# Five fixed codebook jumps and a loop of single jumps, a code table copied by VectorE, and a first mask in two pieces

### What does this kernel compute?

```python
def _L0_cond_ref(x, weight, scale_log, codebook, lora_A, lora_B):
    lora_delta = lora_B @ lora_A * (LORA_ALPHA / LORA_RANK)
    cb = codebook / jnp.clip(jnp.max(jnp.abs(codebook)), 1e-08)
    scale = jnp.exp(scale_log)
    wg = (weight + lora_delta).reshape(O, I // GROUP, GROUP)   # 512 x 512, groups of 128
    normalized = wg / scale
    thresholds = (cb[:-1] + cb[1:]) * 0.5
    idx = jnp.searchsorted(thresholds, normalized, side='left')
    quantized = cb[idx]
    w = jax.lax.stop_gradient(quantized - normalized) + normalized
    w_q = (w * scale).reshape(O, I)
    return x @ (w_q + lora_delta).T
...
x = x + _L0_ffn_ref(_L0_cond_ref(x, ...), L0_ffn_weight_q4, ...)   # 4-bit weight, 512 x 512
x = x + _L1_ffn_ref(_L1_cond_ref(x, ...), W_gate, W_up, W_down)    # 1792 hidden units
```

### What does the change do?

Five jumps are fixed instead of six, and the loop does one jump per pass, with one diagonal buffer instead of two and a count of `max(jumps - 5, 1)` passes in place of `max(jumps - 5, 2) >> 1` passes of two jumps. The ring of masks is laid out anew. The code table (`jump`, `jump_hi`) is copied from PSUM by VectorE instead of ScalarE, ahead of the scaling of tile 1. The first mask is written in two pieces, one for each low tile, each with its own matmuls. The order of the work on VectorE and ScalarE behind the loop moves a little, and ScalarE splits the second block's weight (`w1`) later.

```diff
-FIXED = 6
+FIXED = 5
-RING_LOW = ((0, LOW), (1, LOW), (0, HIGH), (1, HIGH), (0, LOW), (1, LOW))
-RING_HIGH = ((0, LOW), (0, HIGH), (1, LOW), (1, HIGH), (0, HIGH), (1, LOW))
+RING_LOW = ((0, LOW), (1, LOW), (0, HIGH), (1, HIGH), (0, LOW))
+MORE_LOW, MORE_HIGH = (1, LOW), (0, HIGH)
+RING_HIGH = ((1, HIGH), (0, LOW), (1, LOW), (0, HIGH), (1, HIGH))
+MORE_MAX = CODES - 1 - FIXED
...
-        diag = sb("diag", [P, 2, 2, P], F32R)
+        diag = sb("diag", [P, 2, P], F32R)
... ScalarE
-            def diagonal(e, col, parity):
-                act.wait_ge(s["high_used"], e - 5)
-                diagonal_part(0, col, parity)
-                diagonal_part(1, col, parity)
+            def diagonal(e):
+                act.wait_ge(s["high_used"], e - 3)
+                diagonal_part(0, e)
+                diagonal_part(1, e)
...
-            act.wait_ge(s["jump_made"], 1)
-            steps = slice(CODES, 2 * CODES)
-            act.activation(jump_hi[:, :], bank[1][:, steps], ACT.Copy, scale=rpeak[:, 0:1]).then_inc(s["jump_hi_made"], 1)
-            act.activation(jump[:, steps], bank[1][:, steps], ACT.Copy, scale=rpeak[:, 0:1]).then_inc(s["jump_read"], 1)
-            act.activation(jump[:, 0:CODES], bank[1][:, 0:CODES], ACT.Copy, scale=rhalf[:, 0:1]
-                           ).then_inc(s["jump_read"], 1)
...
-            for e in (1, 2, 4):
+            for e in (1, 2):
                 fixed_part(e, 0, jump, CODES + e)
                 fixed_part(e, 1, jump_lo, e)
+            diagonal_part(0, FIXED)
+            diagonal_part(1, FIXED)
             by_scale(2)
             by_scale(3)
-            with act.Fori(0, more) as j:
-                diagonal(2 * j + 6, 2 * j + 6, 0)
-                diagonal(2 * j + 7, 2 * j + 7, 1)
             for t in range(KT):
                 lora_scaled(t)
+            with act.Fori(0, more) as j:
+                diagonal(j + (FIXED + 1))
... (then coded(0), coded(1))
-            act.wait_ge(w1_in, 16)
-            w1_high(0)
-            w1_high(1)
+            w2t_high(1)
+            act.wait_ge(s["high_used"], more + 4)
             w01_high(1)
-            w2t_high(1)
             coded(2)
... (behind x_high(1, k))
-            w1_high(2)
-            w1_high(3)
+            act.wait_ge(w1_in, 16)
+            for k in range(KT):
+                w1_high(k)
... VectorE
-            dve.tensor_scalar(njump[:, :], peak[:, :], -5.0, 2.0, ALU.add, ALU.max).then_inc(s["pairs_made"], 1)
+            dve.tensor_scalar(njump[:, :], peak[:, :], -float(FIXED), 1.0, ALU.add, ALU.max).then_inc(s["more_made"], 1)
...
+            def compare_first(t):
+                parity, place_of = RING_LOW[0]
+                dve.tensor_scalar(above[:, parity, place_of.start + t, :], q[:, t, :], jump[:, 0:1], None, ALU.is_gt
+                                  ).then_inc(s["above_first"], 1)
...
-            def compare(e, col, parity):
-                dve.wait_ge(s["low_used"], e - 1)
-                dve.tensor_scalar(above[:, parity, LOW, :], q[:, LOW, :], jump[:, bass.ds(col, 1)], None,
+            def compare_more(e):
+                parity, place_of = MORE_LOW
+                dve.wait_ge(s["low_used"], 2)
+                dve.wait_ge(s["more_low"], e - 4)
+                dve.tensor_scalar(above[:, parity, place_of, :], q[:, LOW, :], jump[:, bass.ds(e, 1)], None,
                                   ALU.is_gt).then_inc(s["above_low"], 1)
-                dve.wait_ge(s["high_used"], e - 5)
+                parity, place_of = MORE_HIGH
+                dve.wait_ge(s["low_used"], 3)
+                dve.wait_ge(s["high_used"], e - 3)
                 dve.wait_ge(s["q_made"], 3)
-                dve.tensor_scalar(above[:, parity, HIGH, :], q[:, HIGH, :], jump[:, bass.ds(col, 1)], None,
+                dve.tensor_scalar(above[:, parity, place_of, :], q[:, HIGH, :], jump[:, bass.ds(e, 1)], None,
                                   ALU.is_gt).then_inc(s["above_high"], 1)
...
             add_lora(0)
-            dve.tensor_scalar(npairs[:, :], njump[:, :], 1, None, ALU.logical_shift_right).then_inc(s["pairs_made"], 1)
             add_lora(1)
+            dve.wait_ge(s["jump_made"], 1)
+            step_cols = slice(CODES, 2 * CODES)
+            dve.tensor_scalar(jump_hi[:, :], bank[1][:, step_cols], rpeak[:, 0:1], None, ALU.mult).then_inc(s["jump_hi_made"], 1)
+            dve.tensor_scalar(jump[:, step_cols], bank[1][:, step_cols], rpeak[:, 0:1], None, ALU.mult).then_inc(s["jump_read"], 1)
+            dve.tensor_scalar(jump[:, 0:CODES], bank[1][:, 0:CODES], rhalf[:, 0:1], None, ALU.mult
+                              ).then_inc(s["jump_read"], 1)
             dve.wait_ge(s["rscale_made"], 1)
             second_scaled = scaled(1)
...
-            compare_low(0)
+            dve.wait_ge(s["q_made"], 1)
+            compare_first(0)
+            after(second_scaled)
+            compare_first(1)
             compare_low(1)
...
+            compare_low(2)
             add_lora(2)
-            compare_low(2)
             compare_low(3)
             add_lora(3)
             compare_low(4)
-            compare_low(5)
...
             with dve.Fori(0, more) as j:
-                compare(2 * j + 6, 2 * j + 6, 0)
-                compare(2 * j + 7, 2 * j + 7, 1)
+                compare_more(j + FIXED)
... (behind the loop: compare_high(0), levels(0))
+            compare_high(1)
+            compare_high(2)
             dequantised(0)
-            compare_high(1)
-            compare_high(2)
             compare_high(3)
+            compare_high(4)
             with_lora(0)
-            compare_high(4)
-            compare_high(5)
-            with_lora(1)
             levels(1)
             dequantised(1)
+            with_lora(1)
... TensorE
-            keep_warm(WARM_FILL)
+            pe.matmul(bank[0][:, :], idle[:, 0:P], idle[:, :], start=True, stop=True).then_inc(s["more_low"], 1)
+            def add_first(t):
+                pe.wait_ge(s["above_first"], t + 1)
+                parity, place_of = RING_LOW[0]
+                for part in range(2):
+                    pe.wait_ge(s["diag_first"], part + 1)
+                    mm = pe.matmul(acc[t][:, :], diag_fixed[:, 0, part, :], above[:, parity, place_of.start + t, :],
+                                   start=(part == 0), stop=False, skip_group_check=True)
+                return mm
...
+            add_first(0)
+            add_first(1).then_inc(s["low_used"], 1)
-            for e in range(FIXED):
+            for e in range(1, FIXED):
                 add_fixed(e, (0, 1), RING_LOW, "low_used")
             with pe.Fori(0, more) as j:
-                add_jump(2 * j + 6, 0)
-                add_jump(2 * j + 7, 1)
+                add_more(j + FIXED)
             for e in range(FIXED):
                 add_fixed(e, (2, 3), RING_HIGH, "high_used")
```

More of the change, by code:

```diff
@@ L28 @@
 WARM_MORE = 3
-WARM_FILL = 1
 TINY = 1e-8
@@ L95, in build_program @@
         njump = sb("njump", [P, 1], I32)
-        npairs = sb("npairs", [P, 1], I32)
         diag_fixed = sb("diag_fixed", [P, FIXED, 2, P], F32R)
-        diag = sb("diag", [P, 2, 2, P], F32R)
+        diag = sb("diag", [P, 2, P], F32R)
         slog = sb("slog", [P, KT * CG], F32)
@@ L178, in build_program @@
         names = ("tiny", "ones_set", "idle_set", "codes_made", "code_read", "sum_done", "last_done", "scale_made",
-                 "rscale_made", "base_made", "delta_made", "dsb_made", "q_sum", "q_made", "above_low", "above_high",
+                 "rscale_made", "base_made", "delta_made", "dsb_made", "q_sum", "q_made", "above_first", "above_low", "above_high",
                  "diag_made", "diag_act", "diag_pool", "diag_first", "lora_padded", "low_used", "high_used", "place_made", "jump_made",
@@ L186, in build_program @@
                  "gact_made", "h_made", "h_hi_made", "h_lo_made", "down_done", "out_made", "jump_read",
-                 "jump_hi_made", "jump_lo_made", "pairs_made")
+                 "jump_hi_made", "jump_lo_made", "more_made", "more_low")
         s = {n: sem(n) for n in names}
@@ L248, in _ @@
             fixed_part(3, 1, jump_lo, 3)
-            fixed_part(5, 0, jump, CODES + 5)
-            fixed_part(5, 1, jump_lo, 5)
+            fixed_part(4, 0, jump, CODES + 4)
+            fixed_part(4, 1, jump_lo, 4)
             pool.wait_ge(slots_in, 16)
@@ L277, in _, with diagonal_part @@
             act.activation(scale[:, :], slog[:, :], ACT.Exp).then_inc(s["scale_made"], 1)
-            def diagonal_part(i, col, parity):
+            def diagonal_part(i, col):
                 src, at = (jump, col + CODES) if i == 0 else (jump_lo, col)
-                act.activation(diag[:, parity, i, :], con[:, C_ID:C_ID + P], ACT.Copy,
+                act.activation(diag[:, i, :], con[:, C_ID:C_ID + P], ACT.Copy,
                                scale=src[:, bass.ds(at, 1)]).then_inc(s["diag_made"], 1)
-            def diagonal(e, col, parity):
-                act.wait_ge(s["high_used"], e - 5)
```

(98 more changed lines are left out.)

### Where does the old version spend its time?

How to read it: one execution, slowest core, us unless ns; L and a number is a source line. 1 busy time by engine, 2 the same in 40 slices (tenths; PEclk the granted TensorE clock), 3 DMA queues, 4 the chain that set the end, 5 groups by cost and what they waited for, 6 DMA issues and landing times.

```text
span 249.0 us, 3436 instructions
## 1 busy us (share of the span) xinstructions
PE 243.8 (98%) x1122; PEld 198.8 (80%) x1122; DVE 116.1 (47%) x226; ACT 110.7 (44%) x214; POOL 21.3 (9%) x31
## 2 busy tenths in 40 slices
PE   7899999999999999999999999999999999999995
PEld 3477688888889888888888888888888888888894
DVE  4999989996322223233322223334422333222255
ACT  2784889652222515334433533443443344344230
POOL 1456464000000000000000000000000000000000
PEclk9999999999999999999999999999999999999999
DMA  5996239970000000000000000000400000000005
GB/s 172 277 333 211 62 65 388 394 254 0 0 3 0 0 0 0 0 3 1 0 0 0 0 0 0 0 0 0 168 4 0 0 0 0 0 0 0 0 0 168
DMA packets 10863, 15.58 MB, mean 63 GB/s; under 512 B 3620, under 2 KB 6692, under 8 KB 10852
## 3 DMA queue, kind: packets, MB, share of 16 engines
q1 hardware_dynamic: 9732, 13.77, 17.2%
q0 software_dynamic: 832, 1.57, 1.8%
q10 hardware_dynamic: 288, 0.11, 0.2%
HBM read 13.35 MB, written 2.10 MB: 62 GB/s over the span
## 4 chain that ended last, share of the span: by engine, by line
PE 95%; DVE 2%; ACT 1%; issue 0%; DVEq 0%; ACTq 0%
PE bank L1030 20%; PE bank L1029 20%; PE bank L1073 9%; PE bank L1075 9%; PE bank L953 9%; PE bank L954 8%; PE bank L955 8%; PE bank L918 4%; PE bank L926 2%; PE bank L970 1%; PE bank L1061 1%; PE bank L1063 1%; PE bank L1045 1%; PE bank L1044 1%; PE bank L878 1%
## 5 line engine op out<-in xcount | busy, mean ns | idle before, releaser
L1030 PE MATMUL bank<-c_lo,gu_w 128*128 128x512 f32 x216 | 84.0, 389 | 0.0
L1029 PE MATMUL bank<-c_hi,gu_w 128*128 128x512 f32 x216 | 84.0, 389 | 0.0
L821 DVE TENSOR_TENSOR h<-gact,bank 128x512 f32<-128x512 f32 x27 | 18.6, 688 | 85.4 <-PE bank L1030 84.5
L1030 PEld LDWEIGHTS bank<-c_lo,gu_w 128*128 128x128 f32 x216 | 40.6, 188 | 8.4
L1029 PEld LDWEIGHTS bank<-c_hi,gu_w 128*128 128x128 f32 x216 | 40.5, 188 | 8.4
L1073 PE MATMUL bank<-h_hi,d_w 128*128 128x512 f32 x104 | 40.5, 389 | 0.0
L1075 PE MATMUL bank<-h_lo,d_w 128*128 128x512 f32 x104 | 40.5, 389 | 0.0
L476 ACT ACTIVATE gact<-bank 128x512 f32<-128x512 f32 x27 | 16.2, 598 | 43.1 <-PE bank L1030 43.1
L482 ACT ACTIVATE h_hi<-h 128x512 fp32r<-128x512 f32 x27 | 17.1, 632 | 40.8 <-DVE h L821 40.8
L825 DVE TENSOR_TENSOR h_lo<-h,h_hi 128x512 fp32r<-128x512 f32 x27 | 18.7, 692 | 9.8 <-ACT h_hi L482 9.8
L1075 PEld LDWEIGHTS bank<-h_lo,d_w 128*128 128x128 f32 x104 | 19.5, 188 | 4.1
(11 more groups left out here) (148 smaller groups left out, 324.2 us busy)
## 6 DMA issues: line engine op xcount, KB each, us to landing
x<-in_x SPq DMA_DIRECT2D x4, 512.0 KB, 12.8
wg_raw<-in_wg SPq DMA_DIRECT2D x1, 1792.0 KB, 9.2
wu_raw<-in_wu SPq DMA_DIRECT2D x1, 1792.0 KB, 14.3
wd_raw<-in_wd SPq DMA_DIRECT2D x1, 1792.0 KB, 18.4
out_t<-x SPq DMA_DIRECT2D x7, 256.0 KB, 2.3
w<-in_w SPq DMA_DIRECT2D x4, 256.0 KB, 4.1
w_raw<-in_w SPq DMA_DIRECT2D x1, 1024.0 KB, 16.4
q<-in_q SPq DMA_DIRECT2D x1, 512.0 KB, 6.7
```

The lines of the kernel that those rows point to most:

```text
L821: dve.tensor_tensor(h[:, parity, :], gact[:, parity, :], bank[2 * parity + 1][:, :], ALU.mult).then_inc(s["h_made"], 1)
L1029: pe.matmul(bank[2 * parity + part][:, :], w, c_hi[:, k, tok], start=(k == 0), stop=False)
L1030: mm = pe.matmul(bank[2 * parity + part][:, :], w, c_lo[:, k, tok], start=False, stop=(k == KT - 1))
```

### How fast was the old version?

| | |
|---|---|
| median of 3 runs | 250.8 us (250.75 to 250.84) |
| the profiled execution: its own time | 250.74 us |
| the profiled execution: span of its records | 249.0 us |
| TensorE busy | 243.8 us (98% of the span) |
| VectorE busy | 116.1 us (47%) |
| ScalarE busy | 110.7 us (44%) |
| GpSimd busy | 21.3 us (9%) |
| share of TensorE in the chain that ended last | 95% |
| granted TensorE clock | 9 tenths or more in every slice |

### Did it help?

New time over old: 0.9845, so faster.

| | before | after |
|---|---|---|
| median | 250.82 us (250.75 to 250.98) | 246.85 us (246.65 to 248.17) |
| ratio of after to before | | 0.9845, 95% interval 0.9826 to 0.9863 |
| span of the profiled execution | 249.0 us | 245.1 us |
| matmuls in the span | 1122 | 1106 |

The account below looks back on a forecast made before the run. TensorE was taken to set the end where the change acts. Gains of 3.9, 0.4 and 0.2 us made 4.5 us; less about 0.8 us, net 3.7 us, giving 247.1 us, range 246.0 to 249.6 us.

Parts of the forecast that it names:

- The number of jumps: Mask products on TensorE: the codebook has at most eight jumps, six executed likeliest, two fewer than before.
- a codebook of eight: Slower case: no jump removed, two passes each wait near 0.9 us for the one diagonal buffer; 252.1 us, slower 0.08.
- 3.9 us for two jumps: TensorE's chain of mask products: two jumps fewer, eight matmuls of about 0.24 us each, take 3.9 us off.
- 0.4 us from the earlier first mask: Before the first mask product: half a mask instead of 0.83 us starts TensorE 0.4 us earlier.
- VectorE keep pace: Mask compares feeding TensorE: VectorE loses the compares of two jumps too, so it keeps pace.
- The wait for a free mask ahead of the loop: Ring wait on TensorE before the loop, about 0.5 us, shrinks; 0.2 us of the 4.5 us sum.
- 0.8 us given back behind the first weight product: Low part after the first weight product: 1.4 us slack; VectorE and ScalarE, relieved less than TensorE, set about 0.8 us.

### Why was the prediction right?

The time came out as forecast (247.1 us forecast, 246.85 us measured), and the main cause is the one named: **the kernel executes six jumps instead of eight, 16 matmuls fewer, on an engine that sets the end.** The count of TensorE's matmuls fell from 1122 to 1106. With nothing but the loop (two jumps, 16 matmuls) taken out of the old kernel, and VectorE's compares moved ahead of the passes that dequantise the 4-bit weight, the kernel took 247.01 us; with two empty jumps put back into the changed kernel it took 253.42 us. Point by point:

- **The number of jumps: right.** That the codebook has six jumps or fewer was an estimate from the five levels of the search; the loop's one pass (8 matmuls, 1.83 us) bears it out. For a codebook of eight the prediction had a slower kernel, 252.1 us (its terms, 250.8 + 1.8 - 0.4, add up to 252.2). With the changed kernel made to run three passes it took 253.42 us, and an added pass cost 2.1 us of matmuls and 0.9 us for rewriting the one diagonal buffer, as the prediction had priced it. What its sum lacked are the 0.4 us of the front, which did not arrive, and, in the execution with a trace, 1.9 us of waiting for a diagonal of GpSimd.
- **3.9 us for two jumps: right.** From the first mask product to the first weight product it was 15.54 us before. With the loop taken out and the compares moved ahead it was 11.68 us, and in the changed kernel with the old front 22.79 - 11.37 = 11.42 us: 3.9 and 4.1 us less. Sixteen unbroken matmuls at 0.23 us are 3.7 us of that; the rest is short waits between them. (The row of 5.01 us that the prediction read as the low jumps holds 20 of their 24 matmuls; its sum does not use it.)
- **0.4 us from the earlier first mask: the step failed.** The time from the code table product to the first mask product did shrink by 0.4 us, from 3.11 us with the front put back to 2.72 us. But the low jumps that follow then run at VectorE's pace and take 5.51 us instead of 4.99 us. With the new front alone in the old kernel the time was 251.25 us against 251.06 us, a ratio of 1.0003 (0.9989 to 1.0017). The prediction let VectorE keep pace because it loses compares, and priced the start of TensorE's work, not what paced it afterwards: VectorE still had two tile sums of 0.67 us to put between the compares.
- **The wait for a free mask ahead of the loop: right in the sum, too large in the text.** The prediction put the wait at about 0.5 us and said that it shrinks; its 4.5 us hold 0.2 us for it (3.9 and 0.4 us are the others). In the old kernel the last low product and the first of the loop start 0.45 us apart, where an unbroken run has 0.23 us: TensorE lost 0.2 us. In the changed kernel they are 0.24 us apart. So the 0.2 us went; in the changed kernel VectorE's pace, a little earlier, takes at least as much again (two records 0.45 us apart at 14.29 us).
- **0.8 us given back behind the first weight product: the step failed.** The prediction took 1.4 us of slack from the old trace and assumed that VectorE and ScalarE would fall behind by more. In the changed kernel the low part of tile 1 is ready at 24.38 + 0.68 = 25.06 us and the product that it follows ends at 25.78 us: 0.7 us of slack left, and no wait in the chain. From the first weight product to the end of the span it is 222.7 us before and 222.8 us after, so nothing was given back. The prediction had passed over the new order of work, which moves compares ahead of the dequantising passes. That order is no decoration: with the loop taken out and the old order kept, the kernel took 249.05 us, TensorE waiting 0.9 us for a compare; with compares ahead 247.01 us. Whether moving the split of the second block's weight had a share in it stays open: with that move alone undone the kernel took 248.60 us, but the profiled execution lost its 2.1 us ahead of the first mask product, where the LoRA products ran at half their pace, and not there.

So the term that carried the sum was right. Of the three small ones, +0.4, +0.2 and -0.8 us, the first and the last were in truth near zero. Their errors have opposite signs, and that the sum came within 0.25 us of the measured time owes something to luck.

### What carries over to other kernels?

Work that is executed for a worst case on the engine that sets the end is worth its full price when it goes, provided that the engines that feed it are reordered too: here the cut alone gave 2.0 us and with the new order about 4 by the medians, 2.7 and 3.9 us in the traces of the stage itself. A shorter way to an engine's first instruction is worth nothing where a slower feeder paces the instructions behind it; look at who stands in the chain a few instructions later. And a wait of a feeder, or of the weight load, is a cost only as far as the engine that sets the end lost time in it: compare the starts of that engine's own records with those of an unbroken run. Here a wait that the prediction put at 0.5 us cost TensorE 0.2 us.

### What did the runs show that I had not expected?

GpSimd's diagonals of 128 x 128 took 1.03 to 1.21 us in the profiled execution of the changed kernel, but up to 3.24 us in that with three passes, whose program is the same up to there except for one constant. The timeline of GpSimd, first the changed kernel, then the run with three passes:

```profile
9.11 1.21 POOL L241 TENSOR_SCALAR diag_fixed<-con,jump 128x128 fp32r<-128x128 f32 x1 [7.30 <-DVE jump L657]
...
11.50 1.03 POOL L241 TENSOR_SCALAR diag_fixed<-con,jump 128x128 fp32r<-128x128 f32 x1
```

```profile
8.80 3.24 POOL L241 TENSOR_SCALAR diag_fixed<-con,jump 128x128 fp32r<-128x128 f32 x1 [7.00 <-DVE jump L657]
12.03 1.26 POOL L241 TENSOR_SCALAR diag_fixed<-con,jump_lo 128x128 fp32r<-128x128 f32 x1
13.28 2.52 POOL L241 TENSOR_SCALAR diag_fixed<-con,jump 128x128 fp32r<-128x128 f32 x1
```

In the slow case VectorE's compares of 1024 elements were short meanwhile (0.73 us in five of six, where the changed kernel had 0.74 to 0.85 us): it seems that now one engine, now the other goes first. The Trainium skill, page "SBUF — State Buffer", section "Who interferes with whom", says that GpSimd shares one pair of ports with VectorE, that a `tensor_scalar` of VectorE can hold it for a whole instruction, and that the other engine then stands still. The trace is in keeping with that, but no run here took the compares away, so it is not shown. It matters for the changed kernel, since the jumps 3 and 4 that GpSimd serves are needed earlier than the 3 and 5 of before; its one execution of 248.17 us may be such a case, and has no trace.

The executions also differ at the start, ahead of all that the change touches. The four records of the first two LoRA products, in the kernel before and in the changed kernel with the early split of `w1`:

```profile
5.47 1.88 PE L893 MATMUL bank<-lora 128*128 128x512 f32 x4
```

```profile
6.20 3.65 PE L903 MATMUL bank<-lora 128*128 128x512 f32 x4 [0.19 <-DMA lora<-in_lora]
```

So the code table product started anywhere from 7.14 to 9.79 us. What differs is TensorE's clock. The views, and the row on the granted clock in the table of the kernel before, give 1.00 (2.4 GHz) for these stretches too, but only because the trace holds no clock record for them: its first record, of 1.00, begins 4.84 us into the execution with three passes, at 5.12 us in the kernel before, at 5.98 us in the changed kernel, at 7.09 us with the front put back, and at 9.62 us with the early split. Ahead of it the LoRA records start 0.85 to 0.99 us apart, behind it 0.43 us apart: half the pace, as at the lower of the two levels, 1.2 GHz, though no record names it there. In all of these TensorE had begun its first products at 1.3 us. Why the level came later in one execution than in another is open. A single trace is therefore compared from the code table product on, not from the start of the span, and better still from the first mask product on, since with the old front even the stretch between the two took 3.11 to 3.49 us.
